# Loading the first pair of rows ahead of the others, and moving attention, exponentials and roundings by a few steps

## The edit

The rows of pair 0 are cleared, loaded and normalised by themselves, and those of the other pairs later; their transposes follow score chunk 18 of batch 0. Copies and splits in front are put in another order. In the last step the exponentials stand in units 0, 3 and 6, and two roundings of values in units 2 and 5. The last pair's attention, the roundings of two experts' weights, a transpose of the gates and a residual sum stand in other steps.

```diff
-WARM = 18
+WARM = 14
-EXP_LAST, INVERT_LAST = (0, 2, 4), (1, 3, 5)
+EXP_LAST, INVERT_LAST = (0, 3, 6), (1, 4, 7)
+VALUES_LAST = (2, 5)
+KEYS_FIRST_AT = (17, 20)
-SPLIT_0 = {(0, 0): 6, (0, 1): 8, (0, 2): 11, ...}
+SPLIT_0 = {(0, 0): 7, (0, 1): 9, (0, 2): 11, ...}
-... ATTEND_L, TAKE_ATT_L, EXP_L, TURN_ATT_L = ... 10, (11, 12), 13, (15, 16)
+... ATTEND_L, TAKE_ATT_L, EXP_L, TURN_ATT_L = ... 11, (12, 13), 14, (16, 17)
-... TURN_GATES_1 = ... 32
+... TURN_GATES_1 = ... 31
-RESIDUE = (9, 36)
+RESIDUE = (30, 36)
-SPLIT_1 = {(2, 0): 6, (2, 1): 7, (2, 2): 8, (3, 0): 13, (3, 1): 14, (3, 2): 15}
+SPLIT_1 = {(2, 0): 6, (2, 1): 7, (2, 2): 8, (3, 0): 16, (3, 1): 18, (3, 2): 19}
@@ sync
+            def load_x(first, end, loaded):
+                sp.wait_ge(s_set, 1 if first == 0 else 2)
+                for half in range(2):
+                    sp.dma_start(x_rows[ROW2 * half:ROW2 * half + SQ, first:end, :], ...).then_inc(loaded, 16)
             for part, loaded in enumerate((s_wqk, s_wqk2)):
                 sp.dma_start(w_q[:, part], t["wqT"][:, part]).then_inc(loaded, 16)
                 if part == 0:
-                    sp.wait_ge(s_set, 1)
-                    for half in range(2):
-                        sp.dma_start(x_rows[ROW2 * half:ROW2 * half + SQ, :, :], ...).then_inc(s_x, 16)
+                    load_x(0, 1, s_x)
                 sp.dma_start(w_k[:, part], t["wkT"][:, part]).then_inc(loaded, 16)
-            sp.dma_start(ident[:], t["ident"]).then_inc(s_const, 16)
+                if part == 0:
+                    sp.dma_start(ident[:], t["ident"]).then_inc(s_const, 16)
+            load_x(1, PAIRS, s_x_rest)
@@ tensor: turn(b, u)
-                if n >= 2:
+                if n < 2:
+                    pe.wait_ge(s_xT_used, n + 2)
+                else:
                     pe.wait_ge(s_p_lo, n - 1)
@@ tensor: before and among batch 0's scores
-            turn_x(1, 4)
-            turn_x(4, PAIRS)
...
+                if d == WEIGHTS_FOLD_AT[-1]:
+                    turn_x(1, 4)
+                    turn_x(4, PAIRS)
@@ scalar: step(b)
-                    if b and u in (0, 3):
-                        split_values(b, 2 + u // 3)
+                    if b and u in (VALUES_LAST if last else (0, 3)):
+                        split_values(b, 2 + (u > VALUES_LAST[0]))
@@ scalar: in front
-            for g in FOLD_ORDER:
+            for g in FOLD_ORDER[0:2]:
                 take_weights(0, g)
-            for c in range(NCH):
-                split_keys(0, c)
-                if c < 2:
-                    take_queries(0, c)
-            for half in range(2):
-                act.wait_ge(s_xT, half + 2)
-                nc.scalar.copy(xnT[:, pairs, :], ...).then_inc(s_xT_used, 1)
+            take_queries(0, 0)
+            split_keys(0, 0)
+            take_queries(0, 1)
+            for c, g in enumerate(FOLD_ORDER[2:4]):
+                take_weights(0, g)
+                split_keys(0, c + 1)
             take_queries(0, 2)
...
-                if g >= 2:
-                    split_keys(1, g - 2)
+                if g == 2:
+                    split_keys(1, 0)
+            for half in range(2):
+                act.wait_ge(s_xT, half + 2)
+                nc.scalar.copy(xnT[:, pairs, :], ...).then_inc(s_xT_used, 1)
+            split_keys(1, 1)
@@ vector: in front
-            nc.vector.memset(x_rows[:], 0.0).then_inc(s_set, 1)
+            for pairs in (slice(0, 1), slice(1, PAIRS)):
+                nc.vector.memset(x_rows[:, pairs, :], 0.0).then_inc(s_set, 1)
...
             dve.wait_ge(s_x, 32)
-            then(*[nc.vector.bn_stats(stats[:, i, :], x_rows[:, i, :]) for i in range(PAIRS)])
-            variances(0, PAIRS)
-            rsqrt(nrm[:, 0, :], nrm[:, 1, :], nrm[:, 2, :])
-            for i in range(PAIRS):
-                ...
+            moments_of(0, 1)
+            rsqrt(nrm[:, 0, 0:1], nrm[:, 1, 0:1], nrm[:, 2, 0:1])
+            normal_x(0, 1)
+            dve.wait_ge(s_xT, 1)
+            nc.vector.tensor_copy(xnT[:, 0, :], pT[0][:, 0:D]).then_inc(s_xT_used, 1)
+            dve.wait_ge(s_x_rest, 32)
+            moments_of(1, PAIRS)
...
-            for c in range(2):
+            split_queries(0, 0)
+            split_first_keys(0, 0)
+            split_queries(0, 1)
+            for c in range(1, NCH):
                 split_first_keys(0, c)
-                split_queries(0, c)
-            split_first_keys(0, 2)
             for d in range(CHUNKS):
...
+                if d in WEIGHTS_FOLD_AT[0:3]:
+                    rest_of_x(WEIGHTS_FOLD_AT.index(d))
+                if d in KEYS_FIRST_AT:
+                    split_first_keys(1, KEYS_FIRST_AT.index(d))
-            for c in range(2):
-                split_first_keys(1, c)
@@ gpsimd
-            pool.wait_ge(s_xn, PAIRS)
+            pool.wait_ge(s_xn, 1)
```

## The program it belongs to

```python
def reference(x, ctx, mask, Wq, Wk, Wv, Wo, ...):
    xn = layernorm(x)
    q, k, v = (einsum('...i,hio->...ho', a, W) for a, W in ((xn, Wq), (ctx, Wk), (ctx, Wv)))   # 16 heads of 64
    x = x + softmax(where(mask, q @ k.T / sqrt(56), -inf)) @ v @ Wo
    h = rmsnorm(layernorm(x))
    y = layernorm(x) + causal_self_attention(h)       # 16 heads of 8, rotary positions
    h = rmsnorm(y)
    weights = top_2_of_8(softmax(h @ router_w))
    return x + y + sum_e(weights[e] * (silu(h @ w_gate[e]) * (h @ w_up[e])) @ w_down[e])        # M = 448
```

## Where the time went without the edit

| what | value |
|---|---|
| median of 3 runs | 865.61 us (865.3 to 867.42) |
| the profiled execution: time, span | 866.1 us, 864.3 us |
| TensorE busy | 848.6 us (98%) |
| VectorE, ScalarE, GpSimd busy | 615.3 (71%), 563.5 (65%), 582.4 us (67%) |
| mean granted TensorE clock | 0.998 |
| granted clock from 12 to 18 us | 0.72 |
| first product of batch 0's scores starts at | 17.50 us |

### One profiled run, no edit

One profiled execution on the slowest core, in us unless ns is written; L12 is line 12 of the kernel. 1 busy time (PEld: TensorE's weight loads), 2 busy tenths in 40 slices (PEclk: granted clock), 3 DMA queues, 4 the chain that ended last, 5 costly groups with the idle time before them and its releaser, 6 DMA issues. The chain is left out here.

```text
span 864.3 us, 15591 instructions
## 1 busy us (share of the span) xinstructions
PE 848.6 (98%) x5360; PEld 744.1 (86%) x5360; DVE 615.3 (71%) x1720; ACT 563.5 (65%) x1097; POOL 582.4 (67%) x518
## 2 busy tenths in 40 slices
PE   8999999999999999999999999999999999999997
PEld 7689898989898989888988998898989977968796
DVE  6677776777677767687768677777777667677654
ACT  4557675767476757675767576766766677765653
POOL 3856686767677668756875787577757775556554
PEclk9999999999999999999999999999999999999999
DMA  6340322031213031313021302121211040300000
GB/s 218 118 145 19 117 71 65 23 112 30 97 28 116 20 107 28 107 29 108 27 93 34 116 28 77 50 98 47 64 62 48 25 155 1 128 1 1 1 12 11
DMA packets 26771, 57.04 MB, mean 66 GB/s; under 512 B 3461, under 2 KB 20725, under 8 KB 26693
## 3 DMA queue, kind: packets, MB, share of 16 engines
q1 hardware_dynamic: 26692, 56.05, 19.8%
HBM read 55.58 MB, written 0.46 MB: 65 GB/s over the span
## 5 line engine op out<-in xcount | busy, mean ns | idle before, releaser
L1234 DVE TENSOR_TENSOR p_lo<-pT,p_hi 125x512 fp32r<-125x512 f32 (+1 forms) x384 | 239.0, 623 | 163.5 <-ACT p_hi L903 161.4
L903 ACT CAST p_hi<-pT 125x512 fp32r<-125x512 f32 (+1 forms) x384 | 204.1, 534 | 207.6 <-PE pT L516 205.0
L1664 POOL TENSOR_SCALAR p_rows<-p_rows,inv 128x1500 f32<-128x1500 f32 x112 | 170.8, 1526 | 148.9 <-DVE inv L1229 147.4
L1215 DVE CUSTOM_DVE_ANT_0 p_rows<-scores,bias_rows 128x500 f32<-128x500 f32 x336 | 224.6, 669 | 7.5 <-PE scores L505 7.5
L516 PEld LDWEIGHTS pT<-ident,p_rows 128*125 128x125 f32 x1344 | 196.0, 187 | 23.0 <-DVE p_lo L1234 8.5
L516 PE MATMUL pT<-ident,p_rows 128*125 128x128 f32 x1344 | 212.4, 274 | 1.6 <-DVE p_lo L1234 1.6
L1657 POOL TENSOR_SCALAR bias_rows<-raw_mask 128x1500 bf16<-128x1500 uint8 x112 | 162.6, 1452 | 23.4 <-DVE xn L1180 12.4
L894 ACT ACTIVATE p_rows<-p_rows,min_all 128x1500 f32<-128x1500 f32 x112 | 174.1, 1554 | 4.0 <-DVE min_all L1224 4.0
L503 PE MATMUL scores<-kT_hi,q_hi 128*128 128x500 f32 x336 | 158.6, 472 | 2.1 <-DVE kT_lo L1190 1.2
L531 PE MATMUL outT<-p_hi,v_hi 125*128 125x512 f32 (+1 forms) x384 | 147.2, 383 | 0.3 <-DVE p_lo L1234 0.3
L533 PE MATMUL outT<-p_hi,v_lo 125*128 125x512 f32 (+1 forms) x384 | 140.4, 366 | 0.0
(11 more groups left out here) (222 smaller groups left out, 1186.5 us busy)
## 6 DMA issues: line engine op xcount, KB each, us to landing
raw_mask<-in_mask SPq DMA_DIRECT2D x112, 187.5 KB, 2.4
raw_kT<-in_ctxT SPq DMA_DIRECT2D x16, 750.0 KB, 4.3
raw_v<-in_ctx SPq DMA_DIRECT2D x16, 750.0 KB
up_raw<-in_w_up SPq DMA_DIRECT2D x4, 896.0 KB, 4.9
down_raw<-in_w_down SPq DMA_DIRECT2D x4, 448.0 KB, 5.6
w_q<-in_wqT SPq DMA_DIRECT2D x2, 256.0 KB, 3.6
w_k<-in_wkT SPq DMA_DIRECT2D x2, 256.0 KB, 5.1
w_vo<-in_wvT SPq DMA_DIRECT2D x1, 512.0 KB, 4.5
```

The source lines that it names most:

```text
L903: nc.scalar.copy(p_hi[n % NP][:, 0:cols], pT[n % 2][0:KT, 0:cols]).then_inc(s_p_hi, 1)
L1215: nc.vector.tensor_tensor_reduce(out=p_rows[n % SLOTS][:, c * CH:(c + 1) * CH], in0=scores[g % 2][0:TR, 0:CH], in1=bias_rows[mask % MASKS] ...
L1234: nc.vector.tensor_tensor(p_lo[n % NP][:, 0:cols], pT[n % 2][0:KT, 0:cols], p_hi[n % NP][:, 0:cols], ALU.subtract).then_inc(s_p_lo, 1)
L1664: nc.gpsimd.tensor_scalar(p[:], p[:], inv[:, n:n + 1], 1.0, ALU.mult, ALU.mult).then_inc(s_p, 1)
```

## Timing with the edit

Change in run time: +0.7%.

| what | before | after |
|---|---|---|
| median of 8 runs each | 866.64 us (865.3 to 867.9) | 872.47 us (870.06 to 877.32) |
| ratio after to before | | 1.007, 95% interval 1.0048 to 1.0093 |
| the profiled execution: time, span | 866.1, 864.3 us | 873.79, 871.9 us |
| TensorE busy | 848.6 us (98%) | 853.1 us (98%) |
| VectorE busy | 615.3 us | 624.0 us |

The kernel became slower by 0.7%. The last two lines split the span: up to batch 0's first turn it lost 11.7 us; from there to the first expert step it won 1.9 us (692.4 to 690.5), and within the expert steps 2.2 us (120.1 to 117.9). What follows the last expert step takes 11.0 us in both.

What follows compares the result with a forecast made beforehand. TensorE, busy for 98% of the span, was taken to set the time, with gains only where it waits. The terms 0.9 + 1.2 + 0.8 + 1.9 = 4.8 us gave 860.8 us, between 857.8 and 863.8.

Steps and rivals of the forecast that it cites:

- Net 0.9 us: Front of the kernel: first scores about 2 us earlier, less about 1.1 us for seven transposes among batch 0's scores.
- first scores about 2 us earlier: Front: batch 0's first scores near 15.5 instead of 17.5 us, with pair 0 loaded first and a shorter warm-up.
- seven transposes of 1.1 us: Front: the other transposes, 1.70 us before, not saved but done among batch 0's scores for about 1.1 us.
- The first transpose: Front: TensorE's first transpose, which waited 1.45 us for normalised rows until 11.71 us, expected near 9.5 us.
- The other terms: Behind the front: gains of 1.2 us (batch 1's keys), 0.8 us (p_lo) and 1.9 us (behind the cross attention).
- the next keys' low parts: Batch 1's keys, split inside batch 0's scores: the wait of 1.2 us for their low parts should go.
- The waits for p_lo: Last exponentials spread out: about 0.8 of the 1.6 us of waits for p_lo should go.
- The expert steps: Behind the cross attention: fewer waits for k_heads (0.6), silu (0.8), gateT (1.0 us); 1.9 of 2.4 us counted.
- The way to the other side: TensorE idle before first scores, lower clock, copies and splits delaying scores, later attention delaying the end: about 867.5 us; slower 0.05.

## Looking back

### Why the prediction was wrong

**The main cause.** Slower by 5.8 us between the medians (866.64 to 872.47), where 4.8 us faster was forecast: the roots and normalised rows of pairs 1 to 7, eighteen small operations, were moved among batch 0's scores, where VectorE also masks the scores and GpSimd runs instructions of 1.0 to 1.5 us nearly without a gap. With all their operands in SBUF, seven of them stood still while GpSimd's instruction ran: six root operations took 0.78 to 1.37 us where 0.17 us is their own, and one row 1.57 us where 0.34 us is, 6.6 us too much in all. In the kernel before, the like root operations took 0.17 us each, from 9.00 to 11.19 us, while GpSimd had no work (from 1.35 to 13.72 us). In the change the maskings came late behind them, TensorE waited 2.7 and 1.75 us for these, and its clock fell to 1.2 GHz. With the same eighteen operations in the same places, but an operand of each in PSUM, the kernel took 864.42 us; with them left out, 863.02 us. So 8.05 of the 9.45 us that they cost between the medians is the standing still, with the waits and the lower clock that follow it, and at most the remaining 1.4 us is their plain work.

**"Net 0.9 us" in front is the step that failed.** The prediction counted two things there: first scores about 2 us earlier, and seven transposes of 1.1 us put among the scores. Moved work was priced for TensorE alone. What those transposes need, the roots and rows on VectorE, was not priced at all, though in the kernel before GpSimd is busy for 5.74 and VectorE for 3.52 of the 6 us from 30 to 36 us, among the scores. Batch 0's first turn came 11.7 us later (40.75 to 52.47 us) instead of 0.9 us earlier. The transposes themselves took 1.75 us at the lower clock, and 0.98 us where the clock stayed up.

**The first scores gained 1.25 us, not 2.** The first transpose came at 9.69 us, as forecast (9.5). But the third group of folded queries then waited 2.9 us for ScalarE's copies of the folded weights, which had been put behind the first queries and keys, and the first product came at 16.25 us (forecast 15.5). That term was mis-sized; no run took it apart. And the gain was gone before the moved operations began: the fourth group of queries was split behind the first values, which landed at 20.63 instead of 18.63 us, TensorE waited 1.45 us for the maskings behind that split, and the masking of score chunk 9, the last one ahead of the roots, began at 27.51 us, against 27.15 us before.

**The other terms held in size.** The wait of 1.2 us for the next keys' low parts is gone, as forecast. The waits for p_lo fell from 1.6 to 0.6 us, a gain of 1.0 (forecast 0.8); with the later part of the change alone they fell to 1.0 us. The expert steps became 2.2 us shorter (forecast 1.9): the waits for k_heads, silu and gateT went, 2.4 us, and with them 0.6 us for act_f, which the forecast didn't count; waits for gates (0.8), z (0.5) and attT (0.2 us) came. The later part of the change, alone in the kernel before, took 862.64 us beside 866.8 us; that is 4.2 us (2.9 us between the profiled spans) where the forecast had 0.8 + 1.9 = 2.7 us. What was gained there was given back in front, 9.8 us (872.47 - 862.64).

**The way to the other side was named, and given 5%.** It put the time at 867.5 us, with the copies and splits among the scores holding these up, at a lower clock. A hold-up is what happened, but by the roots and rows, which it didn't name. The clock did fall, to 1.2 GHz from about 35 to 52 us, behind the wait of 2.7 us, but it was the smaller part: with filling products in the waits it stayed at 2.4 GHz from 30 to 46 us, and from the masking of chunk 9 to batch 0's first turn 22.4 us passed, against 25.0 us in the change and 13.6 us before.

**Even freed of the standing still, the new front brings nothing.** 864.42 us with the operands in PSUM is not below the 862.64 us of the later part with the old front. By the traces its first turn comes 2.2 us later (42.91 to 40.75), and only the 1.2 us for the next keys comes back. The seven transposes, 1.0 us at full clock, are in that difference. Another 1.0 us is there before the moved operations begin (chunk 9 is masked at 28.13 us, against 27.15 us); the values of batch 0 may have a part in it, which landed at 20.6 to 21.6 us in every kernel with the new front and at 18.6 and 19.2 us in the two with the old one. Why they land later was not tried.

### What to carry to other kernels

When work is moved off the critical path, price it on every engine that has a part in it, at its new place and beside what the other engines run there: an operation that takes 0.17 us alone can last until the neighbour's instruction ends, as at 1.37 us here. Among GpSimd's instructions, write small VectorE operations with an operand in PSUM, as this kernel's other roots already do. And where two parts of a change can be timed apart, time them apart: the later part was a gain of 0.4% that the front hid.

### What the runs showed of the hardware

VectorE's operations were held up by GpSimd until the end of a whole instruction, not slowed by a share. A root operation of 128 x 7 elements that began at 29.40 us, 0.17 us behind a GpSimd instruction of 1.52 us, ended with it at 30.77 us; one that began at 29.20 us, 0.03 us ahead of the same instruction, took 0.17 us. With an operand in PSUM, all took 0.17 us beside like instructions, and the normalised rows 0.34 us each, where rows all in SBUF took up to 1.60 us. The maskings, which read scores from PSUM, took 0.66 to 0.68 us throughout.

The Trainium skill, "SBUF — State Buffer", section "Who interferes with whom", states that a VectorE instruction with two inputs in SBUF, or in a mode that uses both ports, shares a port pair with GpSimd; whoever issues first keeps it for the whole instruction, and one with at most one SBUF input outside those modes does not contend. This case's traces agree, with the numbers above, where VectorE came second. Whether the normalised rows and the root's first step, which have one tensor input each, ran in a mode that uses both ports is not in the traces; that they were held up is.

Such a stall is not a wait in the profile. It stands in the duration: the same form of operation at 0.17 and at 1.37 us is the sign.
